# Source-block pass: rows of q gathered by GpSimd for 4 of 13 groups of cells

**Trace summary.** One profiled execution on the slowest core, in us unless ns is written; L12 is line 12 of the kernel. 1 busy time (PEld: TensorE's weight loads), 2 busy tenths in 40 slices (PEclk: granted clock), 3 DMA queues, 4 the chain that ended last, 5 costly groups with the idle time before them and its releaser, 6 DMA issues.

```text
span 3949.5 us, 104146 instructions
## 1 busy us (share of the span) xinstructions
PE 3769.3 (95%) x42510; PEld 2695.9 (68%) x42510; DVE 2573.1 (65%) x3609; ACT 1395.4 (35%) x3527; POOL 85.1 (2%) x53
## 2 busy tenths in 40 slices
PE   4699999999998799999999999997999999999999
PEld 3488888888887688887888888884444444454444
DVE  7999999999993688888888888875111111111222
ACT  5355555545543355554555455545000000000000
POOL 0000000000000000000000000000000000000000
PEclk9899999999998899999999999999999999999999
DMA  7123223232233733333333333334666566656664
GB/s 238 51 83 99 84 87 93 84 96 88 81 98 140 122 126 129 133 122 125 124 132 131 124 126 129 126 114 144 196 196 197 188 199 196 196 189 207 211 204 139
DMA packets 397700, 547.34 MB, mean 139 GB/s; under 512 B 175743, under 2 KB 335240, under 8 KB 390440
## 3 DMA queue, kind: packets, MB, share of 16 engines
q1 hardware_dynamic: 390856, 537.51, 42.9%
q10 hardware_dynamic: 6624, 6.42, 0.5%
HBM read 434.34 MB, written 109.53 MB: 138 GB/s over the span
## 4 chain that ended last, share of the span: by engine, by line
PE 91%; DVE 4%; SPq 2%; ACT 1%; issue 1%; DMA 1%; ACTq 0%; DVEq 0%
PE py L1579 29%; PE pY L835 10%; PE ph L1298 10%; PE ph L1296 10%; PE pSum L1312 10%; PE pbk L896 8%; PE pA L822 3%; PE ph L1291 3%; PE pX L827 2%; PE pS L826 1%; PE pbk L873 1%; PE ptr L881 1%; DVE prod_raw L1120 1%; PE pg L1567 1%; SPq L1245 1%
## 5 line engine op out<-in xcount | busy, mean ns | idle before, releaser
L1579 PE MATMUL py<-ring_raw,p 128*128 128x512 bf16 (+1 forms) x3822 | 783.4, 367 | 18.0 <-DVE dummy L1739 16.1
L1298 PE MATMUL ph<-q,prod_raw 128*128 128x128 bf16 x7056 | 781.7, 220 | 0.8 <-issue 0.8
L1296 PE MATMUL ph<-p,prod_raw 128*128 (+1 forms) x7056 | 780.9, 220 | 0.0
L1579 PEld LDWEIGHTS py<-ring_raw,p 128*128 128x128 bf16 x3822 | 362.2, 98 | 430.9 <-DVE dummy L1739 16.5
L1296 PEld LDWEIGHTS ph<-p,prod_raw 128*128 128x128 bf16 x7056 | 518.6, 98 | 110.9 <-issue 2.7
L1347 ACT ACTIVATE x<-ph 128x512 bf16<-128x512 f32 x588 | 351.2, 597 | 668.0 <-PE ph L1298 664.7
L1439 DVE SCALAR_TENSOR_TENSOR ring_raw<-ph,x 128x512 f32<-128x512 f32 x588 | 404.3, 688 | 182.0 <-ACT x L1347 170.8
L1312 PE MATMUL pSum<-x,ring_raw 128*128 128x384 bf16 x2401 | 499.6, 327 | 8.9 <-DVE x L1444 8.9
L835 PE MATMUL pY<-p,ring_raw 128*128 128x128 bf16 x7203 | 501.0, 219 | 0.2 <-issue 0.2
L1298 PEld LDWEIGHTS ph<-q,prod_raw 128*128 128x128 bf16 x7056 | 495.8, 98 | 0.0
L1755 DVE TENSOR_TENSOR yt<-py,dinv_row 128x512 f32<-128x512 f32 (+1 forms) x39 | 25.8, 661 | 697.1 <-PE py L1579 697.1
(11 more groups left out here) (322 smaller groups left out, 3906.0 us busy)
## 6 DMA issues: line engine op xcount, KB each, us to landing
ring_raw<-at_dram SPq DMA_DIRECT2D x252, 896.0 KB, 4.8
prod_raw<-lrow_dram SPq DMA_DIRECT2D x147, 768.0 KB, 4.2
at_dram<-ring_raw SPq DMA_DIRECT2D x49, 1568.0 KB, 5.6
prod_raw<-lrow_dram SPq DMA_DIRECT2D x49, 832.0 KB, 4.3
arow_dram<-x SPq DMA_DIRECT2D x147, 73.5 KB
x<-arow_dram SPq DMA_DIRECT2D x147, 54.0 KB
q<-q_dram SPq DMA_DIRECT2D x1, 4704.0 KB, 25.6
ring_raw<-at_dram SPq DMA_DIRECT2D x21, 224.0 KB, 2.5
```

The costliest lines, as they stand in the source:

```text
L1296: nc.tensor.matmul(bank[:, k * P:(k + 1) * P], T[q][:, 0, at:at + P], p_b[:, :, m3, :].rearrange("p a d -> p (a d)"), start=False, stop=False)
L1298: last = nc.tensor.matmul(bank[:, k * P:(k + 1) * P], T[q][:, 1, at:at + P], q3[:, c, m3, :], start=False, stop=m3 == 2 and k == w - 1)
L1579: last = nc.tensor.matmul(py[par][:, 0:w], g3[c % 2][:, 7 * i + m, k, :], ring[i][:, 0:w // P, m, :], start=i == m == k == 0, stop=i == m ...
```

**Old kernel.**

- median of 3 runs: 3951.27 us (3950.59 to 3957.7)
- profiled execution: 3951.36 us, span 3949.5 us
- TensorE busy: 3769.3 us, 95% of the span
- VectorE busy: 2573.1 us, 65%
- ScalarE busy: 1395.4 us, 35%
- GpSimd busy: 85.1 us, 2%
- granted TensorE clock, mean: 0.983

**Computes.**

```python
ef = jnp.concatenate([x[row], x[col], edge_attr], axis=-1)
h = ef @ W1 + b1
mu = jnp.mean(h, axis=0)
var = jnp.mean((h - mu) ** 2, axis=0)
h = (h - mu) * jax.lax.rsqrt(var + BN_EPS) * gamma + beta
h = jax.nn.relu(h)
msgs = h @ W2 + b2
sums = jax.ops.segment_sum(msgs, row, num_segments=n_nodes)
```

**Patch.** For the groups 2, 5, 8 and 11 the three matmuls per cell that pick rows of q are left out. GpSimd gathers the f32 rows of q from device memory instead, one indirect DMA of 128 rows per cell, sixteen a block; the row numbers come from the edge-record pass, where ScalarE keeps the target numbers of every cell (one more read of the bank a step), and GpSimd turns them into integers once a block. TensorE opens the group's bank with a matmul one group ahead (what it leaves there is overwritten), ScalarE copies the gathered rows into the opened bank, and TensorE adds the attributes and p to it. The target numbers of these cells are no longer broadcast and compared. The rows lie in the holes that the q parts of those cells leave. The diff is cut: declarations of semaphores, a constant and most unchanged lines are left out.

```diff
@@ -50,6 +50,8 @@
 QCELLS = (12, 12, 12, 13)
+TAKEN = (2, 5, 8, 11)
+TCELLS = tuple([c for c in range(4 * lo, min(4 * hi, B)) if c // 4 not in TAKEN] for lo, hi in QUARTERS)
 STRIP = 512
@@ -611,6 +614,9 @@
             q3_flat = q3[:].rearrange("p b m d -> p (b m d)")
+            hole = [q3_flat[:, 12 * D * g:12 * D * (g + 1)] for g in TAKEN]
+            q_rows = [h[:, 0:8 * D].bitcast(F32).rearrange("p (c d) -> p c d", d=D) for h in hole]
+            taken_rows = [h[:, 8 * D:8 * D + 8 * B].bitcast(F32).rearrange("p (b c) -> p b c", c=4) for h in hole]
             prod_raw = sb("prod_raw", [P, 2 * 4 * TPB * B], BF16)
@@ -682,8 +688,10 @@
                 pst = xg[0:2]; qst = [xg[2], ring_f[:, 6 * COLS + 2048:6 * COLS + 2560].rearrange("p (b d) -> p b d", d=D)]; w2T, b2rep = in_x1f.take(D), in_x1f.take(D)
-                q3st = [sb(f"q3st{u}", [P, 4, 3, D], BF16) for u in range(2)] + [q3_flat[:, NF * COLS:NF * COLS + 12 * D].rearrange("p (b m d) -> p b m d", b=4, m=3)]
+                q3st01 = sb("q3st01", [P, 2, 4, 3, D], BF16); q3st = [q3st01[:, u] for u in range(2)] + [q3_flat[:, NF * COLS:NF * COLS + 12 * D].rearrange("p (b m d) -> p b m d", b=4, m=3)]
                 q3st.append(in_x1f.take(6 * D).bitcast(BF16).rearrange("p (b m d) -> p b m d", b=4, m=3))
+                tgt_all = q3st01[:].rearrange("p u b m d -> p (u b m d)")[:, 0:B * B].rearrange("p (c b) -> p c b", c=B)
+                row_base = sb("row_base", [P, B])
                 q3_sent = q3_out + [S["pf_in"]]
@@ -743,7 +751,8 @@
                             sp.dma_start(pf, pq_dram[0].rearrange("(b p) d -> p b d", p=P)).then_inc(S["pf_in"], 16)
-                            sp.dma_start(q3[:], q3_dram).then_inc(S["q3_in"], 16)
+                            for lo, hi in zip([0] + [4 * g + 4 for g in TAKEN], [4 * g for g in TAKEN] + [B]):
+                                sp.dma_start(q3[:, lo:hi, :, :], q3_dram[:, lo:hi, :, :]).then_inc(S["q3_in"], 16)
                         if bkt and not (isinstance(s, int) and (s == 0 or s == B - 1)):
@@ -779,6 +788,12 @@
                     drive(pool, step)
+                    pool.wait_ge(S["cells_ready"], B)
+                    pool.wait_ge(S["prod_used"], B)
+                    for i, g in enumerate(TAKEN):
+                        base = row_base[:, 4 * g:4 * g + 4].unsqueeze(1).to_broadcast([P, B, 4])
+                        nc.gpsimd.tensor_tensor(taken_rows[i], tgt_all[:, 4 * g:4 * g + 4, :].rearrange("p c b -> p b c"), base, ALU.add).then_inc(S["a_final"], 1)
+                    pool.wait_ge(S["a_final"], B + len(TAKEN))
                 def pe_1(pe):
@@ -995,7 +1010,10 @@
                             nc.scalar.activation(lo_all[:, :, s:s + 1] if isinstance(s, int) else lo_all[:, :, bass.ds(s, 1)], got[:, 0:1, :].rearrange("p f b -> p b f"), ACT.Copy)
+                            nc.scalar.activation(tgt_all[:, s:s + 1, :] if isinstance(s, int) else tgt_all[:, bass.ds(s, 1), :], got[:, 1:2, :], ACT.Copy)
                             nc.scalar.activation(cells[par][:, 0:8, 0:B], got, ACT.Copy).then_inc(S["cells_ready"], 1)
+                    act.wait_ge(q3_out[0], 64)
+                    act.wait_ge(q3_out[1], 48)
                     drive(act, step)
                 def dve_1(dve):
@@ -1201,6 +1219,16 @@
                 st = ps("st", [P, 512])
+                chosen = [sb(f"chosen{u}", [P, len(TAKEN), 4], I32) for u in range(2)]
+                in_holes = q3_flat[:, 0:144 * D].rearrange("p (t x) -> p t x", t=4)[:, :, 32 * D:32 * D + 8 * B].bitcast(F32).rearrange("p t (b c) -> p t b c", c=4)
+                pq_rows = pq_dram.rearrange("a r d -> (a r) d")
+                
+                def runs_of(k):
+                    own = TCELLS[k]
+                    starts = [i for i, c in enumerate(own) if i == 0 or c != own[i - 1] + 1]
+                    return [(0, 0, 4 * QUARTERS[k][0], QCELLS[k])] + [(1, i, own[i], j - i) for i, j in zip(starts, starts[1:] + [len(own)])]
+                T_RUNS = [runs_of(k) for k in range(4)]
+                T_IN = [16 * len(runs) for runs in T_RUNS]
                 def which(g):
@@ -1232,9 +1260,9 @@
                     def quarter(b, k):
-                        c0 = 4 * QUARTERS[k][0]
                         rows = lrow_dram[b:b + 1] if isinstance(b, int) else lrow_dram[bass.ds(b, 1)]
-                        sp.dma_start(T[k], rows[:, :, c0:c0 + QCELLS[k], :].rearrange("a f c s -> a f (c s)").to_broadcast([P, 2, QCELLS[k] * P])).then_inc(t_in[k], 16)
+                        for f, at, c, n in T_RUNS[k]:
+                            sp.dma_start(T[k][:, f, at * P:(at + n) * P], rows[:, f, c:c + n, :].rearrange("a c s -> a (c s)").to_broadcast([P, n * P])).then_inc(t_in[k], 16)
                     attributes(0, 0)
@@ -1254,6 +1282,20 @@
                 def pool_2(pool):
                     pool.wait_ge(S["rows_set"], 1)
+
+                    def gathers(b, u):
+                        rows = in_holes[:, :, b:b + 1, :] if isinstance(b, int) else in_holes[:, :, bass.ds(b, 1), :]
+                        nc.gpsimd.tensor_copy(chosen[u][:].unsqueeze(2), rows).then_inc(S["rows_chosen"], 1)
+                        put(pool, S["rows_chosen"], b + 1)
+                        for i in range(len(TAKEN)):
+                            if not (isinstance(b, int) and b == 0):
+                                put(pool, S["q_put"], b * len(TAKEN) + (i + 1 - len(TAKEN)))
+                            for k in range(4):
+                                nc.gpsimd.indirect_dma_start(q_rows[i][:, k, :], None, pq_rows, bass.IndirectOffsetOnAxis(ap=chosen[u][:, i, k:k + 1], axis=0)).then_inc(q_rows_in[i], 16)
+                    gathers(0, 0)
+                    with pool.Fori(0, (B - 1) // 2) as n:
+                        for h in range(2):
+                            gathers(n * 2 + (1 + h), (1 + h) % 2)
                 def pe_2(pe):
@@ -1273,8 +1315,12 @@
                     nc.tensor.matmul(st[:, D:2 * D], ones_f[0:3, :], xs[0:3, D:2 * D], start=False, stop=True).then_inc(S["stats_made"], 1)
-                    pe.wait_ge(S["q3_in"], 16)
+                    pe.wait_ge(S["q3_in"], 16 * (len(TAKEN) + 1))
                     pe.wait_ge(S["bound_ready"], 1)
+
+                    def open_bank(b, g):
+                        bank_free(pe, S["z_res"], b, g)
+                        nc.tensor.matmul(banks[which(g)], wvb[:, 0, :], wvb[:].rearrange("p k d -> p (k d)"), start=True, stop=False).then_inc(S["bank_open"], 1)
                     def hidden(b, m, u, g):
@@ -1285,17 +1331,21 @@
                             pe.wait_ge(S["t_ready"], b * 4 + (q + 1))
-                        bank_free(pe, S["z_res"], b, g)
+                        if g in TAKEN:
+                            pe.wait_ge(S["q_put"], b * len(TAKEN) + (TAKEN.index(g) + 1))
+                        else:
+                            bank_free(pe, S["z_res"], b, g)
                         bank = banks[which(g)]
                         w = len(group(g))
-                        nc.tensor.matmul(bank[:, 0:w * P], at_rows[u][:, g, :], wvb[:, 0:w, :].rearrange("p k d -> p (k d)"), start=True, stop=False)
+                        nc.tensor.matmul(bank[:, 0:w * P], at_rows[u][:, g, :], wvb[:, 0:w, :].rearrange("p k d -> p (k d)"), start=g not in TAKEN, stop=False)
                         for k, c in enumerate(group(g)):
                             for m3 in range(3):
-                                nc.tensor.matmul(bank[:, k * P:(k + 1) * P], T[q][:, 0, at:at + P], p_b[:, :, m3, :].rearrange("p a d -> p (a d)"), start=False, stop=False)
-                            for m3 in range(3):
-                                last = nc.tensor.matmul(bank[:, k * P:(k + 1) * P], T[q][:, 1, at:at + P], q3[:, c, m3, :], start=False, stop=m3 == 2 and k == w - 1)
+                                last = nc.tensor.matmul(bank[:, k * P:(k + 1) * P], T[q][:, 0, at:at + P], p_b[:, :, m3, :].rearrange("p a d -> p (a d)"), start=False, stop=g in TAKEN and m3 == 2 and k == w - 1)
+                            for m3 in range(0 if g in TAKEN else 3):
+                                to_q = TCELLS[q].index(c) * P
+                                last = nc.tensor.matmul(bank[:, k * P:(k + 1) * P], T[q][:, 1, to_q:to_q + P], q3[:, c, m3, :], start=False, stop=m3 == 2 and k == w - 1)
                         last.then_inc(S["mm_done"], 1)
                     def sums(b, u, g):
@@ -1314,6 +1364,8 @@
                     def one_block(b, m, u):
                         for g in range(13):
+                            if g + 1 in TAKEN:
+                                open_bank(b, g + 1)
                             hidden(b, m, u, g)
@@ -1339,6 +1391,12 @@
+                    def put_q(b, g):
+                        i = TAKEN.index(g)
+                        act.wait_ge(q_rows_in[i], b * 64 + 64)
+                        act.wait_ge(S["bank_open"], b * len(TAKEN) + (i + 1))
```

(19 more changed lines are left out.)

**Forecast.** The prediction took TensorE to set the pace of the source-block pass; 3951 - 83 (fewer matmuls) + 15 (additional bank read), with a few us of new waits, gave about 3890 us, range 3868 to 4040.

**Effect.** The edit saved 2.3% of the run time.

The changed kernel takes 3861.21 us (median of 4 runs, 3859.39 to 3862.39) against 3950.93 us (median of 4 runs of the kernel before, one more than above); the ratio is 0.977, with a 95% interval of 0.9755 to 0.9786.

A forecast was written before the change was run, and what follows sets the result against it.

The forecast's parts named there:

- The forecast's 83 us: Source-block pass: 16 triples fewer (2.6 us) and four opening matmuls more (0.9 us) save 1.7 us a block over 49 blocks.
- about 15 us: Edge-record pass: TensorE waits for ScalarE's additional bank read, 49 x 0.39 = 19 us, less if the bf16 row is cheaper.
- A few us of new waits: Allowance added to 3951 - 83 + 15 to reach about 3890 us; TensorE was expected to wait little for opening and copy.
- VectorE stays under TensorE: Source-block pass: VectorE compares a sixth less and stays under TensorE's busy time, if not by much.
- The strongest other way: Source-block pass: gathers at 1.73 us each set a 28.7 us block, kernel near 4070 us; chance of slower 0.38.
- the gathers would fit: Source-block pass: GpSimd's sixteen gathers fit into the new 25 us block; held likelier, but not by much.
- 1.55 us a gather: Source-block pass: the most each of sixteen gathers may take within the new 25 us block, with nothing else on GpSimd.

**Why the prediction was wrong: a microsecond price that overlapped away.**

The forecast was 3951 - 83 + 15, and a few microseconds of new waits: 3890 us, not under 3868 us.

- **Main cause of the outcome.** TensorE sets the pace of the source-block pass, and the change takes matmuls from it: 48 matmuls of 128 columns at 0.055 us go, four of 512 columns at 0.21 us come, 48 x 0.055 - 4 x 0.21 = 1.8 us a block. Measured are 27.11 us before and 25.32 us after, 1.79 us less, 86 us over 48 blocks. With only the 48 matmuls put back, as useless ones, the kernel took 3992 us: the gain was gone and 1% lost besides. The forecast's 83 us (1.7 us a block) had this right; the rest is rounding. (Its whole block, 26.6 us, was 0.5 us short, since 0.166 us a triple of matmuls had been read as 0.16; the difference hardly depends on it.)
- **The step that failed: an additional read of the bank in the edge-record pass costs "about 15 us".** I took the whole 0.39 us of such a read, 49 times, because TensorE waits for the last reader. But ScalarE starts its next instruction 0.11 us after the last one while that still runs: 0.39 and 0.33 us lie on each other, and TensorE's wait grew from 0.17 to 0.21 us. The pass's last products come 3.7 us later, and even this is taken in, by the wait for a load right after them, which the change shortens from 10.8 to 7.2 us. The read put alone into the kernel before delays these products by 2.7 us, leaves that wait as it was and changes the time by 1 to 2 us (3 less to 4 more). The busy time of an instruction was read as the time it adds to its engine; the distance between starts was the number wanted, and even 49 x 0.11 = 5 us is more than came.
- **"A few us of new waits" were none.** The allowance of about 7 us between the sum and the forecast had nothing behind it: the opening a group ahead gives ScalarE time to copy, and TensorE runs from group to group as before (busy for 396.7 of 400 us).
- **"VectorE stays under TensorE" was right, and the smaller compares matter little for it.** With the full broadcasts and compares put back VectorE was busy for 362 of 400 us and TensorE for 396, and a block took 25.43 instead of 25.32 us: TensorE then waits once a block, 0.17 us, for VectorE. That kernel took 3877.7 us, some 15 us more; with the broadcasts alone put back it was 3865.0 us against 3863.1 us. The waits are 5 of the 15 us; where the rest comes from is not settled, and up to 6 us of it lie behind the pass, in code that is the same.
- **The strongest other way, 1.73 us a gather, did not come.** A gather is busy for 1.10 us and the next one follows after 0.30 us, so GpSimd needs 22.7 of 25.3 us. That the gathers would fit was held likelier without a row behind it, and they fit by 2.6 us a block. The price had been borrowed from an elementwise add, which is another kind of work. The danger itself was real: with 24 gathers a block instead of 16, GpSimd set the pace at 32.9 us a block and the kernel took 4226 us.

**What to carry to other kernels.**

Where an engine pipelines its instructions, price an added one by the distance of starts in the timeline, not by its busy time; and look whether a wait that comes later takes it in, and whether the change itself alters that wait. Where one engine is the pace without a gap, the sum of what is issued and removed there is the forecast, and an allowance for waits needs a row behind it. A resource that no row prices deserves a bound from the room it has (here 1.55 us a gather), and the first trace or a run with more of it gives the price.

**What the hardware showed.**

The gather has one price beside some of VectorE's instructions and another beside others. The changed kernel's timeline of GpSimd and VectorE, from 2000, 1534 and 1513 us:

```profile
1999.65 0.95 DVE L1495 TENSOR_TENSOR ring_raw<-iota_lo,x 128x1536 bf16<-128x1536 bf16 x1
2000.16 1.26 POOL L1294 DMA_INDIRECT q<-pq_dram,chosen  x1 [0.30 <-issue]
...
2001.72 0.69 DVE L1501 SCALAR_TENSOR_TENSOR ring_raw<-ph,x 128x512 f32<-128x512 f32 x1
2001.73 0.94 POOL L1294 DMA_INDIRECT q<-pq_dram,chosen  x1 [0.30 <-issue]
...
1533.81 0.88 DVE L1488 TENSOR_SCALAR prod_raw<-prod_raw,pid 128x2560 bf16<-128x2560 bf16 x1
1534.02 2.36 POOL L1294 DMA_INDIRECT q<-pq_dram,chosen  x1 [1.17 <-ACT ph L1398]
1534.60 0.96 DVE L1495 TENSOR_TENSOR ring_raw<-iota_lo,x 128x1536 bf16<-128x1536 bf16 x1
...
1513.86 1.45 POOL L1294 DMA_INDIRECT q<-pq_dram,chosen  x1 [0.30 <-issue]
...
1514.31 0.88 DVE L1488 TENSOR_SCALAR prod_raw<-prod_raw,pid 128x2560 bf16<-128x2560 bf16 x1
1515.10 0.95 DVE L1495 TENSOR_TENSOR ring_raw<-iota_lo,x 128x1536 bf16<-128x1536 bf16 x1
```

Laid over VectorE's timeline from 1500 to 2540 us, the 421 gathers that meet neither of the two bf16 compares take 0.94 us (median), also beside the f32 work of L1501 and L1506. The 33 that meet only L1495 take 1.26 us, the 36 that meet only L1488 take 0.94 us, and the 163 that meet both, which follow one another, take 1.08 to 2.37 us, 1.49 us on average.

Their ends show an order. Each of the 196 gathers that meet L1495, alone or with L1488, ends 0.80 to 0.83 us or 0.11 to 0.13 us after the end of a compare that it met: the one from 2000.16 us ends 0.82 us after L1495, the one from 1534.02 us also 0.82 us after L1495, the one from 1513.86 us 0.12 us after L1488. This is what two holds would give, one near a gather's start and one shortly before its end, each until the compare is over. The late one comes with L1488 alone (42 gathers, which L1488 met 0.08 to 0.52 us after their start); 90 gathers that end 0.82 us after L1488 do so while L1495 still runs. The 36 that met only L1488 had begun 0.65 us or more before it. The holds are read from these ends; no run varied them.

The Trainium skill, "SBUF — State Buffer", section "Who interferes with whom", has GpSimd fully blocked off the ports it shares with VectorE while VectorE runs an instruction in a two-port mode, which `tensor_scalar` can enter and `tensor_tensor` cannot; the latter contends with GpSimd's reads. The trace agrees with both: no gather that met the `tensor_scalar` in its first 0.52 us ended before that compare did, and the `tensor_tensor` holds gathers only near their start. Which mode the `tensor_scalar` ran in no run here shows. That a gather reads its row numbers there is a guess that no run here tried. Which of the two compares a gather gets in between, where they follow one another, differs: of those that met both from their start some waited for the first alone (1.20 us) and some for both (2.36 us).

ScalarE's small reads overlap by more than I expected: each is busy for 0.33 to 0.39 us and the next one starts 0.11 us after it, so 0.28 us of the first lie under the second. The Trainium skill, "ScalarE: Activation LUTs", section "What ACT_TABLE_LOAD costs", gives an overlap of about 93 ns for instructions of this kind that follow one another; the trace shows three times that for these reads of 49 columns.
